# The last head pair of an attention stage: another engine scales it, and three orders change

**Trace summary.** How to read it: one execution, slowest core, us unless ns; L and a number is a source line. 1 busy time by engine, 2 the same in 40 slices (tenths; PEclk the granted TensorE clock), 3 DMA queues, 4 the chain that set the end, 5 groups by cost and what they waited for, 6 DMA issues and landing times.

```text
span 280.1 us, 5082 instructions
## 1 busy us (share of the span) xinstructions
PE 261.5 (93%) x1804; PEld 137.4 (49%) x1817; DVE 222.8 (80%) x591; ACT 157.2 (56%) x355; POOL 128.8 (46%) x93
## 2 busy tenths in 40 slices
PE   7999999899999999899999899899999899999993
PEld 2442322232222465455556587655557554665661
DVE  3516999999999998998785987746778448899774
ACT  1337656456545654573776589775741658644450
POOL 4401799999999998644100255400010000000175
PEclk9999999999999999999999999999999999999999
DMA  5996000000000000000500000000000000000000
GB/s 150 297 384 239 2 0 0 4 0 1 0 4 0 0 2 0 2 0 7 221 0 2 1 4 0 2 2 0 1 4 0 2 0 1 2 0 2 1 0 19
DMA packets 5290, 9.50 MB, mean 34 GB/s; under 512 B 2721, under 2 KB 3425, under 8 KB 5010
## 3 DMA queue, kind: packets, MB, share of 16 engines
q1 hardware_dynamic: 5266, 9.19, 9.7%
HBM read 9.06 MB, written 0.13 MB: 33 GB/s over the span
## 4 chain that ended last, share of the span: by engine, by line
PE 47%; DVE 30%; issue 11%; ACT 5%; POOL 4%; DMA 1%; POOLq 0%; DVEq 0%; ACTq 0%
DVE arena L1589 12%; PE ps L1070 6%; PE ps L1055 6%; DVE arena L1552 4%; PE ps L985 3%; PE ps L829 3%; PE ps L1355 3%; PE ps L913 2%; PE ps L793 2%; PE ps L1310 2%; PE ps L1088 2%; PE ps L973 2%; ACT arena L675 2%; PE ps L907 2%; PE ps L1318 2%
## 5 line engine op out<-in xcount | busy, mean ns | idle before, releaser
L509 POOL TENSOR_TENSOR arena<-arena 128x1024 f32<-128x1024 f32 x31 | 72.4, 2356 | 11.7 <-DVE arena L1589 11.6
L1589 DVE TENSOR_TENSOR_SCAN arena<-ps,arena 128x1024 f32<-128x1024 f32 x32 | 72.5, 2280 | 0.6 <-ACT ps L631 0.5
L462 POOL TENSOR_TENSOR rstd<-ve,mhalf 128x2 f32<-128x2 f32 x14 | 9.9, 705 | 93.1 <-DVE ve L1467 85.6
L637 ACT ACTIVATE ps<-ps,aneg 128x510 f32<-128x510 f32 x48 | 29.7, 657 | 14.5 <-PE ps L913 14.4
L1552 DVE TENSOR_TENSOR arena<-ps,arena 128x1024 f32<-128x1024 f32 x26 | 31.2, 1202 | 0.7 <-PE ps L927 0.5
L675 ACT ACTIVATE arena<-ps,cols 128x256 f32<-128x256 f32 x64 | 25.6, 474 | 9.3 <-PE ps L1057 6.3
L913 PE MATMUL ps<-arena 32*128 32x510 f32 x96 | 27.5, 635 | 1.9 <-DVE arena L1552 1.2
L985 PE MATMUL ps<-idle 128*128 128x512 bf16 x97 | 26.5, 381 | 1.6 <-issue 1.4
L927 PE MATMUL ps<-arena 32*128 32x512 f32 x76 | 21.2, 634 | 0.0
L1055 PE MATMUL ps<-xt,arena 64*128 64x256 f32 x64 | 19.0, 407 | 1.6 <-ACT arena L675 1.5
L985 PEld LDWEIGHTS ps<-idle 128*128 128x128 bf16 x108 | 8.1, 99 | 23.5 <-issue 18.6
(11 more groups left out here) (213 smaller groups left out, 573.5 us busy)
## 6 DMA issues: line engine op xcount, KB each, us to landing
arena<-in_w SPq DMA_DIRECT2D x5, 512.0 KB, 5.7
bias<-in_rpb SPq DMA_DIRECT2D x1, 1408.0 KB, 8.5
w<-in_w SPq DMA_DIRECT2D x2, 512.0 KB, 6.2
arena<-in_w SPq DMA_DIRECT2D x1, 1024.0 KB, 11.4
arena<-in_w_conv SPq DMA_DIRECT2D x1, 576.0 KB, 3.8
w_bc<-in_w_bc SPq DMA_DIRECT2D x1, 512.0 KB, 6.1
c<-in_c SPq DMA_DIRECT2D x1, 336.0 KB, 5.3
arena<-in_spread SPq DMA_DIRECT2D x1, 256.0 KB, 6.3
```

The source lines that it names most:

```text
L509: pool.tensor_tensor(hc_of(i), states_of(i), token_row(i, 1), ALU.mult).then_inc(hc_done, 1)
L637: act.activation(a, a, ACT.Exp, scale=aneg[:, q:q + 1]).then_inc(exp_done, 1)
L1589: dve.tensor_tensor_scan(h, decay_banks(i).rearrange("p s l -> p (s l)"), h, 0.0, ALU.mult, ALU.add).then_inc(scan_done, 1)
```

**Starting point.**

| before | us |
|---|---|
| time, median of 3 runs (281.43 to 282.04) | 281.8 |
| profiled execution, its time | 281.84 |
| its span | 280.1 |
| PE, DVE, ACT, POOL busy | 261.5, 222.8, 157.2, 128.8 |
| ScalarE's last exponential with its sum ends | 177.57 |
| reciprocals of the last pair, VectorE | 177.60 to 177.78 |
| transposes of pair 6, PE | 177.47 to 178.54 |
| copies of units 12 (ACT) and 13 (DVE) | 178.88 to 179.47, 179.74 to 180.42 |
| copies of units 14 (ACT) and 15 (DVE) | 180.68 to 181.27, 181.15 to 181.84 |
| copy of the norm turn (ACT) | 180.24 to 180.62 |
| logits of image 0 (PE) and first router operation (DVE) start | 180.95, 181.75 |
| first Gelu of the expert layer (ACT) starts | 182.12 |
| values product of the last four units (PE) | 182.45 to 183.53 |

**Reference program.**

```python
def _L1_conv_ref(x, qkv_w, qkv_b, proj_w, proj_b, rpb):
    ...
    attn = jnp.einsum('bnijd,bniajcd->bnijac', q * scale, k_nb)
    ...
    attn = jax.nn.softmax(attn.reshape(b, nh, h, w, k * k), axis=-1)
    attn = attn.reshape(b, nh, h, w, k, k)
    out = jnp.einsum('bnijac,bniajcd->bnijd', attn, v_nb)
    ...
    out = out @ proj_w.T + proj_b
    return out
...
x = x + _L1_conv_ref(_ln_c(x), ...)
t = _to_tokens(x)
t = t + _L1_ffn_ref(_ln_t(t), ...)     # router: top 2 of 8 experts; gelu
```

**Change tried.** VectorE scales the last pair, right after its reciprocals and ahead of the rows of norm 3; GpSimd scales the other seven. ScalarE copies unit 13 as well as unit 12, and its table load for Gelu stands behind these copies. TensorE turns norm 3 between the two units of the last pair, not ahead of both. VectorE, not ScalarE, copies the turned norm.

```diff
         def probs_copy(eng, u):
...
-            if u % 2 == 0:
-                eng.activation(dst, src, ACT.Copy).then_inc(pt_sb[0], 1)
+            if u % 2 == 0 or u == 2 * IMAGES * HEAD_PAIRS - 3:
+                eng.activation(dst, src, ACT.Copy).then_inc(pt_sb[u % 2], 1)
...
 # GpSimd
-            for v in range(IMAGES * HEAD_PAIRS):
-                if v == IMAGES * HEAD_PAIRS - 1:
-                    norm_scale(3, 0)
+            for v in range(IMAGES * HEAD_PAIRS - 1):
                 pool.wait_ge(inverse, v + 1)
                 w = pr[:, 4 * (v % 4):4 * (v % 4) + 4]
                 pool.tensor_tensor(w, w, spread_last(rrec[:, 4 * v:4 * v + 4], KEYS), ALU.mult).then_inc(normed, 1)
-            for n, im in NORMS[5:-1]:
+            for n, im in NORMS[4:-1]:
                 norm_scale(n, im)
...
 # ScalarE
-                if v == IMAGES * HEAD_PAIRS - 1:
-                    act.preload_act_table(ACT.Gelu)
                 if v >= 1:
                     probs_copy(act, 2 * v - 2)
-            turned(3)
+            probs_copy(act, 2 * IMAGES * HEAD_PAIRS - 3)
+            act.preload_act_table(ACT.Gelu)
             probs_copy(act, 2 * IMAGES * HEAD_PAIRS - 2)
...
 # TensorE
-            def probs_turn(v):
+            def probs_turn(v, *halves):
-                pe.wait_ge(normed, v + 1)
-                for u in (2 * v, 2 * v + 1):
+                if v == IMAGES * HEAD_PAIRS - 1:
+                    pe.wait_ge(last_normed, 1)
+                else:
+                    pe.wait_ge(normed, v + 1)
+                for u in (2 * v + half for half in halves):
...
+                probs_turn(v, 0)
                 if v == IMAGES * HEAD_PAIRS - 1:
                     turn(3, 0)
-                probs_turn(v)
+                probs_turn(v, 1)
...
 # VectorE
+            def last_normalised():
+                v = IMAGES * HEAD_PAIRS - 1
+                dve.wait_ge(inverse, v + 1)
+                w = pr[:, 4 * (v % 4):4 * (v % 4) + 4]
+                dve.tensor_tensor(w, w, spread_last(rrec[:, 4 * v:4 * v + 4], KEYS), ALU.mult).then_inc(last_normed, 1)
+
+            def first_turned():
+                dve.wait_ge(xt_ps[0], 3 + 1)
+                dve.tensor_copy(xt[0:P, 0:HALF], turn_bank(3, 0)[0:P, 0:HALF]).then_inc(xt_sb[0], 1)
...
             inverse_sums(IMAGES * HEAD_PAIRS - 1)
+            last_normalised()
             normed_rows(3, 0)
-            probs_copy(dve, 2 * (IMAGES * HEAD_PAIRS - 2) + 1)
+            first_turned()
             probs_copy(dve, 2 * (IMAGES * HEAD_PAIRS - 1) + 1)
```

More of the change, by code:

```diff
@@ L337, in build @@
         inverse, normed, apr_ps = (sem(n) for n in ("inverse", "normed", "apr_ps"))
-        at_sb = sem("at_sb")
+        at_sb, last_normed = sem("at_sb"), sem("last_normed")
         ih_ps, ih_sb, pad_ready, wq_ps, prod_ready, inv_ps = (sem(n) for n in ("ih_ps", "ih_sb", "pad_ready", "wq_ps", "prod_ready", "inv_ps"))
```

**Outcome.** Change in run time: -0.33%.

| | before | after |
|---|---|---|
| time, median | 281.8 us (281.43 to 282.12, 7 runs) | 280.86 us (280.61 to 281.32, 7 runs) |
| ratio, 95% interval | | 0.9967, 0.9955 to 0.9978 |
| profiled execution, time and span | 281.84, 280.1 | 280.83, 278.9 |
| POOL and DVE busy | 128.8, 222.8 | 127.3, 222.5 |

The kernel is faster by 0.94 us, by the interval 0.6 to 1.3 us. In two later series the kernel before measured 281.57 and 281.59 us; the kernel after was not measured again beside them, and against those its 280.86 us would be 0.71 to 0.73 us less. The two profiled executions already differ by 0.29 us ahead of the change, where the work is the same: the reciprocals of the last pair start at 177.60 us before and 177.31 us after.

What follows compares the result with a forecast made beforehand. The prediction took the end of attention as a relay between engines, with PE idle until the norm turn; moving the scaling to VectorE brings router and experts 0.7 to 0.8 us forward, nearly all kept: 281.1 us, range 280.7 to 281.8.

Steps and rivals of the forecast that it cites:

- The product on VectorE takes 0.83 to 0.9 us, and ends at 1.07 us after the start of the reciprocals: Last pair's scaling on VectorE: 704 columns in 0.83 to 0.9 us, from 177.78 to about 178.67 us.
- Freed of GpSimd, the norm rows take about 0.7 us: VectorE's two norm rows, 1.63 us before, run alone behind the product and end at 179.35 us.
- The norm turn, now between the two heads, ends at 2.1 us and the logits start at 2.65 us: End of attention: norm turn ends near 179.7 us instead of 180.2, logits start near 180.25 instead of 180.95.
- The first head starts at 1.10 us, behind the product: PE turns the last pair's first head from 178.70 to 179.24 us, with unit 12 already copied by ScalarE.
- The table load moves behind two copies and costs nothing: ScalarE's 1.28 us load runs 179.25 to 180.55 us; unit 14's copy ends at 181.14, before its need near 181.7.
- Router 0.7 to 0.8 us earlier, nearly all of it at the end: 281.1 us: Router and experts move forward by 0.7 to 0.8 us, nearly all expected at the kernel's end.
- Slower if the product is itself held up by GpSimd's power: VectorE's product held until 178.15 us, then 1.36 us long; everything behind 0.4 us later, 282.2 us; slower overall had chance 0.08.

**Why the prediction was right.**

Here too, moments are counted from the start of the last pair's reciprocals, and "router" is the first router operation on VectorE, which came at 4.15 us before and at 3.34 us after: 0.81 us earlier.

The main cause: before the change GpSimd's product of the last pair, running from 0.52 us (178.12 us in the trace), held up VectorE's first norm row, which took 1.37 us where the same instruction takes 0.34 us; TensorE's norm turn waited for that row, and all transposes, logits, router and experts behind. Moving the product to VectorE, alone, brought the router forward by 0.44 us; leaving the product on GpSimd and only issuing the two norm rows in a form that isn't held up brought the same 0.44 us. The traces show why both stop there, at the same next wait: ScalarE's copy of unit 12 (the first half of the pair ahead), which frees the bank for the heads and stood behind the table load, ended at 1.87 us in both, and the last pair's heads (the transposes of its two units) started at 2.01 and 2.02 us. (With the product left on GpSimd, the product itself ended at 1.90 us, so there the two waits lie too close for the trace to part.) The other 0.37 us of the 0.81 us come from the orders. The copies ahead of the load, with VectorE copying the norm turn, bring 0.18 us (router at 3.53 us with the turn still ahead of both heads), and the turn between the heads 0.19 us. With the product back on GpSimd and all the orders kept, only 0.12 us were left.

- *The product on VectorE takes 0.83 to 0.9 us, and ends at 1.07 us after the start of the reciprocals.* Right: 0.89 us, at 1.10 us. A product of 1,024 columns on the same engine (1.20 us) sized it.
- *Freed of GpSimd, the norm rows take about 0.7 us.* Right: 0.60 us, in every kernel with the product on VectorE, and 1.63 us again when it was put back on GpSimd.
- *The norm turn, now between the two heads, ends at 2.1 us and the logits start at 2.65 us.* Right: 2.10 us and 2.62 us. The turn between the heads is worth 0.19 us: with it ahead of both heads the router came at 3.53 us and not 3.34 us.
- *The first head starts at 1.10 us, behind the product.* This step was off: it started at 1.28 us. The product ended at 1.10 us and ScalarE's copy of unit 12, the wait that ended last, at 1.14 us, since it cannot start before TensorE has turned that unit. PE started 0.14 us behind the copy, and that step makes most of the miss: the forecast had allowed 0.03 us for it. It cost nothing in the sum, since the turn and the second head followed without a gap and ended at 2.54 us, where 2.7 us was forecast.
- *The table load moves behind two copies and costs nothing.* Right: the copy of unit 14 ended at 3.52 us, where 3.54 us was forecast, ahead of the values product at 4.23 us. The move is needed: with the load back ahead of the copy of unit 12 the first head waited for its bank until 2.02 us and the router came at 4.09 us. So is VectorE's copy of the norm turn: with ScalarE copying it behind the load, the router also came at 4.09 us.
- *Router 0.7 to 0.8 us earlier, nearly all of it at the end: 281.1 us.* The router came 0.81 us earlier, the residual sum 4.5 us later also 0.81 us, and the time fell by 0.94 us to 280.86 us. The excess of 0.13 us is not explained; it lies within the interval of 0.6 to 1.3 us, and mean spans differ by 0.75 us (279.68 us in 33 later executions of the kernel before, 278.93 us).
- *Slower if the product is itself held up by GpSimd's power.* This did not happen. In the trace the power is shown from 177.17 to 177.86 us, the product started inside it at 177.52 us and took 0.89 us; held until 177.86 us, it would have taken over 1.1 us (an estimate: 0.34 us of waiting and the forecast's 0.83 us at least).

The Trainium skill, "SBUF — State Buffer", section "Who interferes with whom", says that `tensor_scalar` can use a two-port mode in which it and GpSimd exclude each other for a whole instruction, and that the form that also writes out its accumulator does not. The traces agree: 1.37 us against 0.41 us for the same row beside the same GpSimd product. The same section says that a VectorE instruction with two SBUF inputs contends with a GpSimd instruction that reads SBUF. One row of the trace of the kernel before is in keeping with it (GpSimd's product at 167.67 us, 0.17 us behind the start of two such VectorE additions, took 1.52 us, where the others take 1.36 us; no run tried it); beside the two-column power they do not, as far as its shown span goes: the product took 0.89 us in all five kernels with it on VectorE. There the measurement decides.

**What to carry to other kernels.**

When an instruction takes several times its usual duration and ends together with one on GpSimd, suspect that it was held up, count the held-up instruction as the cost, and ask which wait it feeds: the cure can be the engine of the long operation or the form of the short one. At the end of a stage that passes from engine to engine, list for each step every wait (data, bank, copy, table load) with its end; removing the latest buys only the distance to the next, and here two different cures of the first wait both stopped at the same next one, a copy behind a table load, after 0.44 us; the reordered copies and the turn between the heads brought another 0.37 us. A trace names one wait, the one that it takes to have ended last: where two end within 0.05 us, compare the step from each to the start with the same step elsewhere. Count such gains from a mark just ahead of the change, as executions differed by more than 0.2 us before they reached it.

**What the runs showed of the hardware.**

- An instruction's form decided whether it was held up: `TENSOR_SCALAR` on 128x128 f32 took 1.37 us beside GpSimd's product, `TENSOR_SCALAR_CACHE_REDUCE` on the same operands 0.41 us. The plain form, running free, takes 0.34 us.
- A GpSimd power on two columns, shown as 0.69 us, did not visibly hold up a VectorE product that began inside it (0.89 us).
- Before any of the changed work, the same opening differed between executions: the first four transposes on TensorE took 0.87 us in the trace of before and 0.60 us in that of after, behind 11 products on idle data that took 4.88 us and 4.07 us, at a granted clock shown as 1.0 in both (in the kernel with the other form of norm rows 4.86 us of such products stood ahead of transposes of 0.60 us, so the two do not go together). That is 0.27 us of the 0.29 us ahead of the change.
